# Activation maxima built from ScalarE magnitudes and rounding moved to GpSimd in the last feed-forward; a norm's residual moved to ScalarE

### What does this kernel compute?

```python
def _L2_ffn_ref(x, norm_weight, gate_w, w1, b1, w2, b2):   # x is the layer norm of the residual
    t = x * rsqrt(mean(x * x) + 1e-6) * norm_weight
    ...                                                     # 8 experts, top 2, on t
    return x + out
def _L3_ffn_ref(x, w1, conv_w, conv_b, w2):
    def act_quant(x):
        scale = 127.0 / clip(max(abs(x), axis=-1), 1e-05)
        return clip(round(x * scale), -128, 127) / scale
    h = bit_linear(x, w1)             # act_quant(x) times ternary weights, 256 -> 1024
    h = depthwise_conv1d(h)           # 3 taps along the sequence
    h = silu(h)
    return bit_linear(h, w2)          # act_quant(h) times ternary weights, 1024 -> 256
x = x + tanh(g_ffn[2]) * _L2_ffn_ref(_layernorm(x), ...)
x = x + tanh(g_ffn[3]) * _L3_ffn_ref(_layernorm(x), ...)
```

### What was edited?

In layer 3's feed-forward ScalarE writes the magnitudes of each pair of chunks into a free buffer right behind their SiLUs, VectorE folds the pairs with three maxima of 1,024 columns and one of 512 in place of one reduction of 4,096, and GpSimd does the bounding and rounding of both halves in place of VectorE. In layer 2's norm VectorE multiplies the two scales into one and writes the rows once; three small operations prepare the residual's scale and shift, and ScalarE applies them to all 16 tiles behind the router's Exp. For layers 1 and 2 ScalarE's roots for the second half stand before the copy of the first logits.

```diff
-HALF = {3: 7, 5: 15}
+HALF = {3: 7, 5: 16}
-SILU = (0, 2, 1, 3, 4, 5, 6, 7)
+SILU = (0, 2, 1, "0:2", 3, "2:4", 4, 5, 6, "4:6", 7, "6:8")
@@ GpSimd, layer 3
+                    for g in range(GROUPS):
+                        for h in range(2):
+                            a = act3[:, g % 2, :, h * 256:(h + 1) * 256]
+                            pool.wait_ge(q3_p, Q3P * g + 9 + h)
+                            nc.gpsimd.tensor_scalar(a, a, 127.0, MAGIC, ALU.min, ALU.add).then_inc(diag_done, 1)
@@ ScalarE, layer 2
+            def residual():
+                act.wait_ge(ln_v[5], 2 * HALF[5] + 3)
+                for t in range(TILES):
+                    ins = nc.scalar.activation(x_res[:, t, :], x_res[:, t, :], ACT.Identity,
+                                               scale=sml[:, 7, t:t + 1], bias=sml[:, 9, t:t + 1])
+                ins.then_inc(ln_x, 1)
@@ ScalarE, layers 1 and 2
+                    half_roots(u, 1)
                     logits(l, 0)
-                    half_roots(u, 1)
                     logits(l, 1)
@@ ScalarE, layer 3
+                def sizes(g, c):
+                    if c == 0 and g:
+                        act.wait_ge(q3_p, Q3P * (g - 1) + 4)
+                    act.wait_ge(silu_done, len(SILU) * g + SILU.index(f"{c}:{c + 2}"))
+                    nc.scalar.activation(size[:, c:c + 2], act3[:, g % 2, c:c + 2], ACT.Abs).then_inc(silu_done, 1)
                 def integers(g):
-                        act.wait_ge(q3_p, Q3P * g + 8 + h)
+                        act.wait_ge(diag_done, DIAGS + 2 * g + h + 1)
...
                         middle(g, 6)
+                        sizes(g, 0)
                         middle(g, 7)
                         silu(g, 3)
                     if g:
                         integers(g - 1)
                     if g < GROUPS:
-                        silu(g, 4, 5, 6, 7)
+                        sizes(g, 2)
+                        silu(g, 4, 5, 6)
+                        sizes(g, 4)
+                        silu(g, 7)
+                        sizes(g, 6)
@@ VectorE, layer 2
                     rsqrt(6, 7, 11)
+                    then(nc.vector.tensor_tensor(q(11), q(11), q(8), ALU.mult))
...
-                if u == 5:
-                    ins.then_inc(ln_x, 1)
-                    dve.wait_ge(ln_x, 2 * g + 1)
-                    x = x_res[:, 4 * g:4 * g + 4, :].rearrange("p t d -> p (t d)")
-                    nc.vector.scalar_tensor_tensor(x, xn.rearrange("p t d -> p (t d)"), tg[:, 4 + l:5 + l], x,
-                                                   ALU.mult, ALU.add).then_inc(ln_x, 1)
-                    dve.wait_ge(ln_x, 2 * g + 2)
-                    for t in range(4):
-                        ins = nc.vector.tensor_scalar(xn[:, t, :], xn[:, t, :], sml[:, 11, 4 * g + t:4 * g + t + 1], None,
-                                                      ALU.mult)
@@ VectorE, layer 3
-                    dve.wait_ge(silu_done, NJ3 * (g + 1))
-                    then(nc.vector.tensor_reduce(amx[:], a.rearrange("p c t -> p t c"), AX.X, ALU.max,
-                                                 apply_absolute_value=True))
+                    dve.wait_ge(silu_done, len(SILU) * g + SILU.index("2:4") + 1)
+                    then(nc.vector.tensor_tensor(size[:, 0:2], size[:, 0:2], size[:, 2:4], ALU.max))
+                    dve.wait_ge(silu_done, len(SILU) * g + SILU.index("4:6") + 1)
+                    then(nc.vector.tensor_tensor(size[:, 0:2], size[:, 0:2], size[:, 4:6], ALU.max))
+                    dve.wait_ge(silu_done, len(SILU) * g + SILU.index("6:8") + 1)
+                    then(nc.vector.tensor_tensor(size[:, 0:2], size[:, 0:2], size[:, 6:8], ALU.max))
+                    then(nc.vector.tensor_tensor(amx[:], size[:, 0], size[:, 1], ALU.max))
...
-                    for h in range(2):
-                        at = slice(h * 256, (h + 1) * 256)
-                        dve.wait_ge(q3_p, k + h + 1)
-                        nc.vector.tensor_scalar(a[:, :, at], a[:, :, at], 127.0, MAGIC, ALU.min, ALU.add).then_inc(q3_p, 1)
```

More of the change, by code:

```diff
@@ L72 @@
 HALVES = (3, 5)
-HALF = {3: 7, 5: 15}
+HALF = {3: 7, 5: 16}
 OUT = {0: B, 1: B, 2: B, 3: B}
-Q3P = 9
+Q3P = 10
 H3 = 1024
@@ L78 @@
 CONV_PE, CONV_DVE = (0, 2, 3, 4, 5), (1, 6, 7)
-SILU = (0, 2, 1, 3, 4, 5, 6, 7)
+DIAGS = 3 * len(CONV_PE)
+SILU = (0, 2, 1, "0:2", 3, "2:4", 4, 5, 6, "4:6", 7, "6:8")
 COLS = {}
@@ L269, in build @@
         probs2 = xng[:].rearrange("p a t d -> p (a t d)").rearrange("p (n q) -> p n q", q=512)
+        size = wide[:].rearrange("p (c t) -> p c t", t=512)
         def probs_at(t, h):
@@ L1191, in conv @@
                             last = CONV_PE[(m - 2) % len(CONV_PE)]
-                            pe.wait_ge(silu_done, NJ3 * ((m - 2) // len(CONV_PE)) + SILU.index(last) + 1)
+                            pe.wait_ge(silu_done, len(SILU) * ((m - 2) // len(CONV_PE)) + SILU.index(last) + 1)
                         y, h = two(PS[:, 6 + m % 2, :]), two(hid[:, g % 2, c, :])
@@ L1216, in quantised @@
                     if g >= 0:
-                        pe.wait_ge(q3_p, Q3P * g + 1)
+                        pe.wait_ge(q3_p, Q3P * g + 4)
                         if g == 0:
@@ L1226, in quantised @@
                     if g >= 0:
-                        pe.wait_ge(q3_p, Q3P * g + 4)
+                        pe.wait_ge(q3_p, Q3P * g + 7)
                         to_rows(3, lambda t: q3g[:, g % 2, 2, t:t + 1]).then_inc(hrow_mm, 1)
@@ L1646, in _ @@
                     nc.scalar.activation(gt[:, 3, :], gt[:, 2, :], ACT.Exp).then_inc(route_e, 1)
+                    if l == 2:
+                        residual()
                     sparse(l)
@@ L1780, in normed @@
                     ins = nc.vector.tensor_scalar(y, x, mv[:, at, 0:1],
-                                                  sml[:, 9 if u == 1 else 8, at:at + 1], ALU.subtract, ALU.mult)
+                                                  sml[:, {1: 9, 5: 11}.get(u, 8), at:at + 1], ALU.subtract, ALU.mult)
                 return xn, ins
@@ L1803, in layernorm_quantised @@
                 q = lambda n: sml[:, n, :]
-                k = 2 * GROUPS
+                k = 1
                 def then(ins):
@@ L2019, in stats_out0, with residual_scales @@
                                        x_res[:, ds(2 * b + t, 1), :].rearrange("p t d -> p (t d)")).then_inc(ln_s, 1)
+            def residual_scales():
+                gate, n = tg[:, 6:7], 2 * HALF[5]
+                nc.vector.tensor_scalar(sml[:, 7, :], sml[:, 8, :], gate, 1.0, ALU.mult, ALU.add).then_inc(ln_v[5], 1)
+                nc.vector.tensor_scalar(sml[:, 6, :], sml[:, 8, :], gate, None, ALU.mult).then_inc(ln_v[5], 1)
+                dve.wait_ge(ln_v[5], n + 2)
+                nc.vector.scalar_tensor_tensor(sml[:, 9, :], mv[:, :, 0], -1.0, sml[:, 6, :], ALU.mult, ALU.mult
+                                               ).then_inc(ln_v[5], 1)
             def route(l):
@@ L2030, in route @@
                 for g in range(GROUPS):
+                    if l == 2 and g == 2:
+                        residual_scales()
                     dve.wait_ge(lgn_mm, GROUPS * (l - 1) + g + 1)
@@ L2220, in sparse @@
                 keys_low(l + 1, 0)
+                if l == 2:
+                    dve.wait_ge(ln_x, 1)
                 for t in range(0, TILES, 2):
@@ L2286, in chunks @@
                         if g >= 2 and c == 0:
-                            dve.wait_ge(silu_done, NJ3 * (g - 1))
+                            dve.wait_ge(silu_done, len(SILU) * (g - 1))
                         dve.wait_ge(h_mm[3], NJ3 * g + c + 1)
@@ L2347, in quantised @@
                                                 ALU.mult).then_inc(q3_p, 1)
-                    for h in range(2):
-                        at = slice(h * 256, (h + 1) * 256)
-                        dve.wait_ge(q3_p, k + h + 1)
-                        nc.vector.tensor_scalar(a[:, :, at], a[:, :, at], 127.0, MAGIC, ALU.min, ALU.add).then_inc(q3_p, 1)
-                    k += 4
+                    k += 2
                     assert k == Q3P * (g + 1)
```

### What does the profiler show before the change?

One profiled execution on the slowest core, in us unless ns is written; L12 is line 12 of the kernel. 1 busy time (PEld: TensorE's weight loads), 2 busy tenths in 40 slices (PEclk: granted clock), 3 DMA queues, 4 the chain that ended last, 5 costly groups with the idle time before them and its releaser, 6 DMA issues.

```text
span 1739.2 us, 30063 instructions
## 1 busy us (share of the span) xinstructions
PE 1380.8 (79%) x9618; PEld 977.5 (56%) x9619; DVE 1002.1 (58%) x2344; ACT 826.7 (48%) x1659; POOL 656.2 (38%) x711
## 2 busy tenths in 40 slices
PE   1499949997998497999996699736799867995875
PEld 1155528974555286999973455425677634554333
DVE  6266664344886732343344577772344457868797
ACT  2055545433787243555533478313455344882332
POOL 4363241012740277447035563017633345622000
PEclk9999979998999698999998789868899987998988
DMA  8996320058870234353135994113452379930001
GB/s 266 246 169 90 41 83 1 1 163 210 115 100 25 80 118 146 112 188 117 39 131 163 210 118 60 43 43 114 147 175 95 128 202 185 130 48 1 1 12 37
DMA packets 143757, 189.22 MB, mean 109 GB/s; under 512 B 21808, under 2 KB 110256, under 8 KB 143600
## 3 DMA queue, kind: packets, MB, share of 16 engines
q0 software_dynamic: 79264, 103.35, 32.3%
q1 hardware_dynamic: 64384, 84.41, 14.7%
HBM read 128.96 MB, written 50.99 MB: 103 GB/s over the span
## 4 chain that ended last, share of the span: by engine, by line
PE 54%; DVE 18%; issue 7%; DMA 6%; ACT 5%; POOL 4%; another core or an unknown queue 3%; SPq 1%; ACTq 1%; DVEq 0%; POOLq 0%
PE PS L1097 9%; PE PS L1077 9%; PE PS L931 6%; PE PS L871 6%; PE PS L906 3%; PE PS L1089 3%; DVE nm L1896 3%; DMA stack<-mt 2%; PE PS L881 2%; DVE amx L2333 2%; PE PS L914 1%; DVE xng L1780 1%; DMA qk_parts<-q_parts 1%; PE PS L772 1%
## 5 line engine op out<-in xcount | busy, mean ns | idle before, releaser
L1896 DVE TENSOR_REDUCE nm<-PS 128x2 f32<-128x512 f32 x512 | 336.0, 680 | 131.2 <-PE PS L871 52.9
L1097 PE MATMUL PS<-weights,hh 128*128 x936 | 191.6, 294 | 21.8 <-DVE hl L2183 12.8
L1077 PE MATMUL PS<-weights,xh 128*128 x468 | 174.0, 426 | 20.1 <-issue 12.2
L871 PE MATMUL PS<-stack 48*128 48x256 f32 x1024 | 141.0, 356 | 59.9 <-DVE nm L1896 26.4
L587 POOL DMA_DIRECT2D stack<-mt x128 | 71.5, 558 | 266.3 <-ACT mt L1423 263.9
L1097 PEld LDWEIGHTS PS<-weights,hh 128*128 128x128 f32 x936 | 153.9, 195 | 27.4 <-issue 26.4
L871 PEld LDWEIGHTS PS<-stack 48*128 48x128 f32 x1024 | 84.8, 204 | 146.3 <-DVE nm L1896 72.3
L1414 ACT ACTIVATE probs<-PS 128x512 f32<-128x512 f32 x256 | 139.0, 595 | 54.8 <-PE PS L914 31.2
L1414 ACT ACTIVATE xng<-PS 128x512 f32<-128x512 f32 x256 | 139.0, 595 | 51.5 <-PE PS L914 29.5
L1527 ACT ACTIVATE hh<-PS 128x512 fp32r<-128x512 f32 x117 | 66.1, 596 | 157.8 <-PE PS L1089 125.1
L1097 PE MATMUL PS<-weights,hl 128*128 x468 | 134.0, 286 | 1.0 <-issue 1.0
(11 more groups left out here) (310 smaller groups left out, 3056.1 us busy)
## 6 DMA issues: line engine op xcount, KB each, us to landing
stack<-qk_parts POOLq DMA_DIRECT2D x128, 256.0 KB, 4.1
qk_parts<-stack SPq DMA_DIRECT2D x32, 512.0 KB
qk_parts<-q_parts SPq DMA_DIRECT2D x32, 512.0 KB, 7.8
stack<-qk_parts POOLq DMA_DIRECT2D x128, 128.0 KB, 3.6
weights<-W_dram POOLq DMA_DIRECT2D x12, 1024.0 KB, 7.7
ys_sorted<-yo SPq DMA_DIRECT2D x78, 128.0 KB
wide<-ctxT_dram SPq DMA_DIRECT2D x16, 512.0 KB, 7.6
weights<-W_dram POOLq DMA_DIRECT2D x12, 512.0 KB, 5.3
```

The costliest lines, as they stand in the source:

```text
L871: mm = pe.matmul(PS[:, (2 * t + h) % 3, qt * S:(qt + 1) * S], q[rows, qt * P:(qt + 1) * P], kk[rows], start=(l > 0 or qt == 0), stop=(l > ...
L1077: add = lambda x, w: pe.matmul(PS[:, hid_bank(p) + h, :], x[:, p, c, :], w, start=False, stop=True, skip_group_check=True)
L1097: add = lambda x, w: pe.matmul(o, x, w, start=False, stop=True, skip_group_check=True)
L1896: nc.vector.tensor_reduce(nm[:, j % 2, at:at + 2], PS[:, (2 * t + h) % 3, :].rearrange("p (q n) -> p q n", q=2), AX.X, ALU.max, negate=Tru ...
```

### How fast was the old version?

| what | value |
|---|---|
| time of the profiled execution | 1741.06 us |
| its span in the trace | 1739.2 us |
| granted TensorE clock, mean of the span | 0.908 |
| busy: TensorE / VectorE / ScalarE / GpSimd | 1380.8 / 1002.1 / 826.7 / 656.2 us |
| busy in 1660 to 1680 us (middle of the last feed-forward): TensorE / VectorE / ScalarE / GpSimd | 17.70 / 17.28 / 5.58 / 0.00 us |

### What happened to the run time?

The edit hardly moved the run time (+0.49%).

The changed kernel takes 1751.34 us (median of 10 runs, 1746.74 to 1754.65), the kernel before in the same series 1742.61 us (10 runs, 1739.12 to 1745.3). The ratio is 1.0049, with a 95% interval of 1.0035 to 1.0063: slower by 8.7 us. The profiled execution's span is 1748.8 us, 9.6 us longer than that of before, so the two traces show the whole difference.

The account below looks back on a forecast made before the run. The prediction took VectorE to carry most of the last feed-forward's chain. That part losing 13.5 to 15 us, perhaps 1 more, against 9.5 to 10 won in the norm and under 1 in layer 1, gave about 5 us slower: 1748.5 us, range 1737 to 1759.

Parts of the forecast that it names:

- the forecast signs: Last feed-forward 13.5 to 15 us lost; layer 2's norm (feeding the third layer) about 9.5 to 10 us won.
- GpSimd's price: Last feed-forward's rounding: an estimated 5.4 us per 2,048-column half, 10.8 for two; integers complete 5.5 us later.
- The way to the other side: GpSimd's two roundings take only some 3 us a half; a period shrinks by 1 us, ending near 1731 us; faster 0.2.
- The clock term: Last feed-forward: TensorE, idle longer, gets a lower clock, perhaps 1 us more lost.
- the forecast 3.6 to 4: Last feed-forward: growth in us of each period, reduce to reduce, counted three times.
- The tail: Last feed-forward, after the last maximum: about 1.6 us lost.
- The norm: Layer 2's norm: 1.28 us addition and about 1.1 us scaling leave VectorE per group; with the roots, 9.5 to 10 us won.
- the wait for the roots: Layer 2's norm: roots placed before the logits copy take away a 4.2 us wait.
- The maxima: Last feed-forward, per period: 3.1 us in place of 7.1 behind the last SiLU, against 2.1 us more for two Abs passes.

### Why was the prediction right, and where its sum was off?

**The main cause.** The changed kernel is slower because GpSimd's bounding and rounding, two halves of 7.08 us for each of four groups, stand on the chain between the scaling and the integers, where VectorE takes 1.2 us a half. With the rounding put back on VectorE, and everything else left as changed, the kernel takes 1710.4 us in place of 1751.3: the move to GpSimd costs 41 us, of which the traces place 38. A turn, from one group's maximum to the next group's, takes 33.6 us with it and 24.4 without it (about 27.9 in the kernel before). What else the change does wins 34 us against the 1744.6 us that the kernel before took beside it: 14.4 for the norm of layer 2 (1730.2 us with that alone), and the other 19.8 for the maxima from ScalarE's magnitudes, of which the traces place about 13. The two together leave a loss of 6.7 us (from unrounded times); the measured loss of 8.7 us differs from it by the 2.0 us by which the kernel before was slower in the later series.

**Direction and time.** Forecast were 1748.5 us in a range of 1737 to 1759, with "slower by over 0.3%" likeliest; measured are 1751.3 us, slower by 0.49%. The two parts had the forecast signs: a last feed-forward that loses more than the norm of layer 2 wins. But the sizes fit less well than the total. The feed-forward was to lose 13.5 to 15 us and lost 24.8 by the traces (21 us by the medians, 1751.3 against 1730.2 with the norm alone); the norm won more than its 10 us, and 2.8 us more came in stretches that the change hardly touches. That the total missed by only 3 us is in part luck.

**GpSimd's price was the mis-sized term.** The prediction took 2.84 us for a one-operation instruction on 1,024 columns, doubled it, less a start-up, to 5.4 us, and used this for an instruction with two operations. The doubling was right: with the second operation left out a half took 5.37 us. What was missed is that GpSimd pays for the second operation, 1.71 us a half; over eight halves 13.7 us, and leaving it out brought the kernel down by 14.5 us, to 1736.8. Behind the start of the scaling the integers were forecast complete after 14.9 us and were so after 18.5. The way to the other side that the prediction named, GpSimd at 3 us a half, is not what happened; no form of 2,048 columns in the trace of before is that cheap either, the shortest taking 3.60 us.

A rule of the Trainium skill bears on this. "GPSIMD Engine Reference", in its section on engine selection, says that GpSimd is about twice as slow as VectorE for elementwise work with two inputs and that with one input it is "roughly line-rate". This case's trace disagrees with the second half: with one input of 2,048 f32 columns GpSimd took 5.37 us for one operation and 7.08 us for two, VectorE 1.22 us for the same two. The measurement decides.

**The clock term had the wrong sign.** The prediction allowed for perhaps 1 us more since TensorE would idle longer and get a lower clock. The granted clock did fall where TensorE waits: 0.51 from 1642.3 to 1650.9 us. But the convolution that TensorE does there runs beside ScalarE's work and is done before the maximum is complete. In the part of the turn that waits for TensorE, from the finished maximum to the scaling, the granted clock rose. The windows of the kernel before, over that part (start:end, length, busy time of PE, PEld, DVE, ACT, POOL, then the granted clock, 1.00 being 2.4 GHz):

```profile
1636.40:1645.70 9.30, 9.18 (x27) 4.31 (x28) 6.38 (x13) 0.69 (x1) 0.00 (x0) 0.82 0.01 2
```

The kernel after, the stretch before that part and the part itself:

```profile
1642.30:1650.90 8.60, 5.03 (x6) 1.85 (x6) 3.70 (x4) 7.15 (x8) 0.00 (x0) 0.51 0.00 0
1650.90:1659.30 8.40, 7.82 (x28) 3.70 (x28) 7.09 (x14) 2.07 (x3) 0.00 (x0) 1.00 0.01 2
```

Before, TensorE had stood idle for 4 us while the long reduction ran, and began this part at a lower clock (0.65 from 1636.4 to 1640.5 us): two of its convolution matmuls took 1.7 us. After, TensorE had worked for 5 us and stood idle for only 0.5 us before the short maximum was complete, and two of them take 0.86. From the end of the maximum to the first scaling there are 9.4, 9.2 and 8.8 us before, in the three turns, and 7.7 in each after. With GpSimd's one-operation price, the one that was forecast, the turn grew from about 27.9 to 30.1 us, 2.2 in place of the forecast 3.6 to 4; this clock accounts for most of the gap.

**The tail was forecast too short.** It was to lose 1.6 us; from the last SiLU to the end of the span there are 26.3 us before (1712.93 to 1739.2) and 33.2 after (1715.61 to 1748.8), 6.9 more. Twice the second operation is 3.4 of the missing 5.3 us. The rest is TensorE: with the halves of the integers 7.2 us apart it stood idle for 3.6 us before the last sixteen matmuls, and they took 3.6 us at a granted clock of 0.50, where before all thirty-two of the last group took 3.7 us at 1.00. With one operation in GpSimd's instruction it stood idle for 1.9 us there, and the sixteen took 1.9 us at 1.00.

**The norm was forecast a little small.** 9.5 to 10 us, and under 1 for layer 1; 14.4 us were measured with it alone, and 12.3 in the norm's stretch of the traces before and after. The mechanisms were right: two passes of VectorE over each group gone, and the wait for the roots gone from 4.21 us. With the order of the roots alone, 5.1 us came (an interval of 0.5 to 10 us), of which 4 are that wait; the prediction counted no gain in TensorE's clock, and the last transposes and the logits behind them then ran in 0.55 and 0.7 of their time.

**The maxima.** Forecast as 4 us less for the maximum and 2.1 us more for two Abs passes, a turn. With the rounding on VectorE the turn went from about 27.9 to 24.4 us, 3.5 less: the 1.9 us that were forecast and the 1.1 to 1.6 us that TensorE's clock gave back. The first maximum came 3.3 us earlier, close to the 3 that the forecast's terms give (1 us for an Abs, 4 less for the maximum), but by another way: no Abs stood on the chain there. VectorE, which still had two chunks to scale, did its three pairwise maxima and the last one back to back (1613.6 to 1618.0 us), and the last Abs had ended 0.2 us before it was needed. In all the traces place 12.8 us of the 19.8 that the medians give; the intervals of the two medians, 5 and 8 us to either side, are wide enough for the rest.

### What carries over to other kernels?

Price an instruction moved to GpSimd from a row of the same form and the same number of operations; here the minimum beside the addition cost a third more time (7.08 us against 5.37). Then ask whether it overlaps anything on the chain. An engine with no work in a stretch is the right place for an operation only if nothing waits for it there: ScalarE's residual in layer 2, 8 us long, cost nothing, and GpSimd's rounding, in an engine that had nothing else to do there, cost 41 us, because the integers, and behind them the next group's maximum, wait for it. And where a change has parts of both signs, time each alone: here the fastest kernel of the six, at 1710.4 us, is the change without its GpSimd part.

### What did the runs show of the hardware?

- GpSimd's tensor_scalar on 128 x 2,048 f32 in place took 5.37 us with one operation (add) and 7.08 us with two (minimum, add), with a spread under 0.04 us, whatever VectorE did beside it. VectorE did the two operations in 1.22 us.
- While GpSimd worked, in each of three groups one of VectorE's four tap additions took about 3 us in place of 0.74, and the other three took 0.74 (the twelve additions of the first tap took 736 to 3,032 ns in the changed kernel, and 737 to 750 ns with the rounding on VectorE). With one operation in GpSimd's instruction two in each group were held up, the longest taking 4.12 us. VectorE had time to spare there (it idled for 1.3 us or more behind them, until ScalarE's next magnitudes), so it cost nothing; what holds them up wasn't tested.
- Shortening the operation that TensorE waits for gave more than its own length: with 0.3 to 1.2 us of idle time before them in place of 2.2 to 4.0 us, TensorE's next matmuls ran at the full clock (0.86 us for a pair of f32 matmuls of 512 columns, 1.71 us at the half clock), and the way from the maximum to the scaling shrank by another 1.1 to 1.6 us.
